# Causal attention on one core: which PSUM banks take the five groups of transposes

**Profiler page.** The page is one execution under the profiler, slowest core; times in us unless marked ns, Lnnn a source line. Parts: engine busy times, 40 slices in busy tenths (PEclk is TensorE's granted clock), DMA queues, the critical chain, the costliest instruction groups (busy, mean ns, idle before and its releaser), DMA issues.

```text
span 1252.1 us, 21979 instructions
## 1 busy us (share of the span) xinstructions
PE 1133.1 (90%) x7102; PEld 777.9 (62%) x7102; DVE 925.4 (74%) x3272; ACT 644.3 (51%) x1668; POOL 444.5 (35%) x720
## 2 busy tenths in 40 slices
PE   0967769999998849999999999999999999999997
PEld 0866625666666635666666666666666666656676
DVE  1597968999989458777777777777777878756767
ACT  0220035555555326666666666666666677654441
POOL 0426331333313024434343334444343455333310
PEclk9997988999999879999999999999999999999999
DMA  9100030000000000000000000000000000000000
GB/s 272 38 1 1 1 102 1 1 1 2 1 2 1 1 1 1 1 2 1 1 2 1 2 1 1 1 2 2 1 1 1 2 2 1 2 1 4 9 10 15
DMA packets 19952, 15.26 MB, mean 12 GB/s; under 512 B 2432, under 2 KB 18816, under 8 KB 19712
## 3 DMA queue, kind: packets, MB, share of 16 engines
q1 hardware_dynamic: 19840, 13.86, 3.8%
HBM read 12.81 MB, written 1.05 MB: 11 GB/s over the span
## 4 chain that ended last, share of the span: by engine, by line
PE 73%; DVE 14%; issue 6%; ACT 3%; POOL 3%; DMA 1%; SPq 1%; DVEq 0%; POOLq 0%
PE bank L1454 13%; PE bank L1448 12%; PE bank L1484 11%; PE bank L1405 8%; PE bank L1753 5%; PE bank L1774 4%; PE bank L969 4%; PE bank L1425 3%; PE bank L1433 3%; DVE prob L1244 2%; PE bank L954 2%; DVE xm_e L719 1%; ACT prb L1508 1%; PE bank L929 1%; PE bank L947 1%
## 5 line engine op out<-in xcount | busy, mean ns | idle before, releaser
L1534 POOL TENSOR_SCALAR prb<-prb,rnorm 128x512 f32<-128x512 f32 (+3 forms) x512 | 273.5, 555 | 374.3 <-DVE rnorm L1608 374.3
L1508 ACT ACTIVATE prb<-prb,negmax 128x512 f32<-128x512 f32 (+3 forms) x512 | 280.4, 549 | 112.9 <-DVE negmax L1590 112.9
L1590 DVE CUSTOM_DVE_ANT_0 prb<-bank,mask 128x512 f32<-128x512 f32 (+3 forms) x512 | 218.8, 484 | 23.5 <-PE bank L1448 23.5
L1454 PE MATMUL bank<-ident,prb 128*128 128x128 f32 x1280 | 170.2, 276 | 8.3 <-DVE prbT L1601 3.4
L1454 PEld LDWEIGHTS bank<-ident,prb 128*128 128x128 f32 x1280 | 138.6, 141 | 41.0 <-issue 25.7
L1448 PE MATMUL bank<-kT,qT 64*128 64x512 f32 (+3 forms) x1024 | 160.6, 451 | 0.2 <-DVE negmax L1590 0.2
L1484 PE MATMUL bank<-prbT,vv 128*64 128x512 f32 (+3 forms) x1024 | 151.9, 439 | 0.0
L1516 ACT ACTIVATE prbT<-bank 128x512 f32<-128x512 f32 x128 | 76.5, 598 | 112.9 <-PE bank L1454 112.9
L1599 DVE COPY prbT<-bank 128x512 f32<-128x512 f32 x128 | 88.5, 691 | 36.0 <-PE bank L1454 32.0
L1484 PEld LDWEIGHTS bank<-prbT,vv 128*64 128x64 f32 x1024 | 63.4, 136 | 83.1 <-issue 83.1
L1448 PEld LDWEIGHTS bank<-kT,qT 64*128 64x128 f32 x1024 | 90.7, 186 | 28.4 <-issue 11.9
(11 more groups left out here) (427 smaller groups left out, 2018.5 us busy)
## 6 DMA issues: line engine op xcount, KB each, us to landing
x<-in_x SPq DMA_DIRECT2D x2, 512.0 KB, 6.2
ew2T<-in_ew2T SPq DMA_DIRECT2D x1, 1024.0 KB, 8.4
ew<-in_ew SPq DMA_DIRECT2D x1, 1024.0 KB, 5.7
wq<-in_Wq SPq DMA_DIRECT2D x2, 512.0 KB, 5.3
wk<-in_Wk SPq DMA_DIRECT2D x2, 512.0 KB, 7.6
wv<-in_Wv SPq DMA_DIRECT2D x1, 1024.0 KB, 8.2
out<-res SPq DMA_DIRECT2D x16, 64.0 KB, 1.5
wmod<-in_wmod SPq DMA_DIRECT2D x2, 384.0 KB, 6.2
```

The costliest lines, as they stand in the source:

```text
L1454: last = T.transpose(into[:, at + (qc - kc) * P:at + (qc - kc + 1) * P], prb[j % 2][:, i, p_at[qc] + kc * P:p_at[qc] + (kc + 1) * P], iden ...
L1508: A.activation(v, v, ACT.Exp, scale=-1.0, bias=negmax[j % 2][:, place[qc], i:i + 1], accum_out=rowsum[j % 2][:, place[qc], i:i + 1]).then_ ...
L1534: last = G.tensor_scalar(v, v, rnorm[j % 2][:, place[qc], i:i + 1], 1.0, ALU.mult, ALU.mult)
L1590: V.tensor_tensor_reduce(prb[j % 2][:, i, p_at[qc]:p_at[qc] + (qc + 1) * P], s_of(j, s, i, qc), mask[:, (NT - 1 - qc) * P:S], 1.0, LARGEST ...
```

**Starting point.**

| | us |
|---|---|
| median of 3 runs | 1255.46 (1252.87 to 1256.94) |
| the profiled execution | 1253.41 |
| its span, first to last instruction | 1252.1 |
| attention, from the first transposes of unit 0 to those of unit 63 | 469 to 1108 |
| PE busy | 1133.1 (90%) |
| DVE busy | 925.4 (74%) |
| ACT busy | 644.3 (51%) |
| POOL busy | 444.5 (35%) |

**Computes.**

```python
q = (x @ Wq).reshape(B, S, 2, h, dh)      # h = 16, dh = 64, and k, v alike
s1 = where(causal, einsum('bshd,bthd->bhst', q1, k1) * scale, neg_inf)
s2 = where(causal, einsum('bshd,bthd->bhst', q2, k2) * scale, neg_inf)
a1, a2 = softmax(s1), softmax(s2)
o = einsum('bhst,bthd->bshd', a1, v1) - lam * einsum('bhst,bthd->bshd', a2, v2)
return (o.reshape(B, S, h * dh) * (1 - LAMBDA_INIT)) @ Wo
```

**Change tried.** The five groups of transposes get five banks. Part 4 stays in bank 2, part 0 in bank 3, part 1 in bank 7. Parts 2 and 3 move to banks 4 and 5 (`PAIR[0]`, the pair of step 0 of the scores), and in the last unit to banks 0 and 1. Since the claims follow the banks, PE's waits move with them. Where the mixture's first use of bank 4 and of banks 0 and 1 comes after these transposes, waits for their copies are added.

```diff
--- before.py
+++ after.py
@@ -1307,7 +1307,10 @@
         PAIR = (bank[4:6], bank[0:2], bank[2:4])
         (BK, BQ), BO, BM = PAIR[1], bank[6], bank[7]
         TURNS = (4, 0, 1, 2, 3)
-        TURN_BANK = {4: bank[2], 0: bank[3], 1: BM, 2: bank[2], 3: bank[3]}
+
+        def turn_bank(j, part):
+            last = (BK, BQ) if j == UNITS - 1 else PAIR[0]
+            return {4: PAIR[2][0], 0: PAIR[2][1], 1: BM, 2: last[0], 3: last[1]}[part]
 
         def s_of(j, s, i, qc):
             return PAIR[s][i][:, s_at[qc]:s_at[qc] + (qc + 1) * P]
@@ -1457,7 +1460,7 @@
 
             def turn(j, part):
                 T.wait_ge(at_norm, 3 * j + (2, 2, 3, 3, 1)[part])
-                into = TURN_BANK[part]
+                into = turn_bank(j, part)
                 claim(into)
                 if part in (0, 2):
                     last = turned(j, part // 2, 0, 0, into)
@@ -1513,7 +1516,7 @@
                     A.wait_ge(at_tr, 5 * j + TURNS.index(part) + 1)
                     if j:
                         A.wait_ge(at_pv, j)
-                    A.activation(prbT[:, part // 2, 0:S], TURN_BANK[part][:, :], ACT.Copy).then_inc(at_pta, 1)
+                    A.activation(prbT[:, part // 2, 0:S], turn_bank(j, part)[:, :], ACT.Copy).then_inc(at_pta, 1)
 
             def apply(j):
                 if j % 2 == 1:
@@ -1596,9 +1599,9 @@
                     if j:
                         V.wait_ge(at_pv, j)
                     if part < 4:
-                        V.tensor_copy(prbT[:, part // 2, pt_at[1]:pt_at[1] + 4 * P], TURN_BANK[part][:, :]).then_inc(at_ptv, 1)
+                        V.tensor_copy(prbT[:, part // 2, pt_at[1]:pt_at[1] + 4 * P], turn_bank(j, part)[:, :]).then_inc(at_ptv, 1)
                     else:
-                        V.tensor_copy(prbT[:, :, pt_at[2]:pt_at[2] + 2 * P], TURN_BANK[4][:, :].rearrange("p (i c) -> p i c", i=2)).then_inc(at_ptv, 1)
+                        V.tensor_copy(prbT[:, :, pt_at[2]:pt_at[2] + 2 * P], turn_bank(j, 4)[:, :].rearrange("p (i c) -> p i c", i=2)).then_inc(at_ptv, 1)
 
             def normalise(j, s):
                 V.wait_ge(at_exp, 8 * j + EXPS[s + 1])
@@ -1716,6 +1719,8 @@
             def turn(b):
                 if b == 0:
                     T.wait_ge(at_max, 8 * UNITS)
+                    T.wait_ge(at_pta, 2 * (UNITS - 1))
+                    T.wait_ge(at_ptv, 3 * (UNITS - 1))
                 T.wait_ge(mx_xhat, 2 * b + 2)
                 if free["turn"]:
                     T.wait_ge(*free["turn"])
@@ -1750,6 +1755,7 @@
                     T.wait_ge(mx_h1, HALF * b + j - 1)
                 else:
                     T.wait_ge(mx_h, 1)
+                    T.wait_ge(*((at_pta, 2 * UNITS), (at_ptv, 3 * UNITS))[j])
                 T.matmul(F01[j % 2][:, :], ew1[:, j // HC, (j % HC) * P:(j % HC + 1) * P], hTm[b % 2], start=True, stop=True).then_inc(mx_up, 1)
 
             def bias(b):
```

**Forecast.** PE was taken to set the pace, with pauses hidden in its busy time. Gains of 12.9 + 4.7 + 3.2 = 20.8 us gave 1232.6 from the profiled execution, 1234.7 from the median; forecast 1234, range 1229 to 1240.

**Effect.** Faster: a run takes 1.4% less time than it did.

The changed kernel took 1237.29 us (median of 4 runs, 1236.14 to 1240.12), the kernel before 1255.93 us (4 runs, 1252.87 to 1256.94): a ratio of 0.9856 with a 95% interval of 0.9834 to 0.9878, 18.6 us less. Compared once more (the first of the experiments), it took 1237.16 us against 1257.77: 0.9828 (0.981 to 0.9847), 20.6 us less. 1234 was forecast, with 1229 to 1240 as the range.

What follows compares the result with a forecast made beforehand.

Steps and rivals of the forecast that it cites:

- What bounds: In the steady part of the attention PE sets the pace; its stops, hidden in the busy column, are time of the kernel.
- Part 2: Transposes into bank 4 no longer wait for DVE's copy of part 4: 0.23 us per odd, 0.20 per even unit, 12.9 us.
- POOL had room: POOL's normalised values, needed by transposes of parts 2 and 3, are not late: 0.9 us to spare.
- Part 3: Transposes into bank 5 wait for ACT no more; they had no pause, so no gain by itself.
- Step 2: Scores in banks 2 and 3 stop waiting for DVE's copy of part 3: 0.08 us in 59 units, 4.7 us.
- Step 0: Scores newly wait for copies of parts 2 and 3; four tenths of a us to spare, so zero cost.
- Units 0 to 2: Early units where DVE is behind with the splits; it copies without waiting, 1.1 us a unit, 3.2 us in all.
- The end: Unit 63 and the mixture: part 2 stops waiting, but the first `widen` waits for ACT's copy; net 0, plus or minus 0.4.
- the rival without the early units: Units 0 to 2 give nothing because DVE's splits take it all: 17.6 us gained, 1237 us; chance 0.06.

Runs made afterwards that it cites:

- the first of the experiments: The changed kernel measured again with no edit, against the kernel before: 1237.16 us, ratio 0.9828, 20.6 us less.
- the banks with the old waits: The changed kernel with all its banks, but parts 2 and 3 still wait for the copies of parts 4 and 0: 1251.1 us, ratio 0.9947 to the kernel before.
- one half alone: The kernel before with only part 2 moved to bank 4 (bank 0 in the last unit), part 3 staying in bank 3: 1243.04 us, ratio 0.9883.
- part 3 alone: The kernel before with only part 3 moved to bank 5 (bank 1 in the last unit), part 2 staying in bank 2: 1249.93 us, ratio 0.9941.
- the changed kernel with one more copy: The changed kernel with DVE copying part 1 twice in every unit: 1245.97 us, ratio 0.9913; attention 7.7 us more than without the extra copy.

**Why the prediction was right.**

*What bounds.* Right: the pauses that only the starts of the matmuls showed were worth their full length, under a row with 99.5% of busy PE (563.28 of 566.02 us).

*Part 2.* Forecast 0.23 and 0.20 us in odd and even units. The unit pair went from 10.53 + 9.70 to 10.26 + 9.41 us at the median and by (565.54 - 549.10) / 28 = 0.59 us on average, against 0.43 + 0.16 = 0.59 with step 2. By the starts of the matmuls, the stretches from the first to the last transpose of units 3 to 62 became 12.7 us shorter together; 12.9 were forecast. That it was the wait and not the change of bank is shown by the banks with the old waits, and that POOL had room by the pauses not coming back.

*Part 3.* I wrote that it had no pause, so nothing by itself. That was too quick: once part 2 is early, part 3 stops 0.10 us in the even units for ACT's copy of part 0, if it stays in bank 3. Within the whole change the move prevents this, so the sum did not suffer; the price of one half alone did.

*Step 2.* 0.08 us, shown by part 3 alone: 4.1 us against 4.7. In the whole change, what units 3 to 62 lost outside their transposes is 4.7 us.

*Step 0.* Taken at zero; it is zero in the steady part, with 0.36 us of cover measured against the 0.39 read off. In unit 0 of the first profiled execution it did wait some 0.1 us.

*Units 0 to 2.* 3.2 forecast, 32.75 - 29.39 = 3.4 measured, 3.1 in the kernel that leaves them out.

*The end.* Net 0 forecast, 0.1 gained from the first transpose of unit 63 to the first `widen`.

The sum, 20.8 us, met the attention's 20.7, and term by term (12.7, 4.7 and 3.4 against 12.9, 4.7 and 3.2), so it is no luck of errors that cancel. The time was forecast 3.3 us too low. A part of that is the base: the profiled execution of before, 1253.41 us, had the shortest prelude of the eleven (469.1 us, as one other; the rest up to 474.7), and I set the forecast between that execution and the median instead of at the median. From the 1255.9 and 1257.8 us of the two comparisons the sum gives 1235.1 and 1237.0; measured were 1237.3 and 1237.2. So the base explains 1.1 us of the 3.3. The other 2.2 us did not come back in the second comparison; the first one's interval, 15.3 to 20.8 us less, just reaches the sum.

Two slips of the prediction change nothing of this. It divides 566.02 us by 28 unit pairs, though that window has 0.48 us of unit 62 in it (565.54 gives the same 20.2 us). And the rival without the early units, 17.6 us, comes to 1238 by the median, not 1237.

**What to carry to other kernels.**

A busy engine can still be waiting, as PE here, with a pause of 0.19 or 0.23 us in every unit and 562.80 of 565.54 us shown as busy: compare the starts of equal instructions in a row, not the busy share. If that engine sets the pace and no other wait stands ready to take the gap over, multiply it by the number of rounds. When several groups go through few banks, list for each the reader that frees its bank and when; give a group whose bank frees late one that has been free longest, and leave the busiest bank for the last group, by when its reader is through. Before you count one half of such a move alone, ask what the first pause was covering.

**What the runs showed of the hardware.**

From the end of DVE's copy of part 4 to the load of part 2's weights it takes 115 ns in the kernel before and 70 ns with the banks of the change and the old waits (medians of units 3 to 61). By those 45 ns the pauses differ, 0.19 and 0.23 us before against 0.15 and 0.18, though in unit 22 of both the copy begins 0.56 us before the start of part 1's last transpose. In unit 23 of the kernel before the copy ends at 706.02, in unit 23 of the other at 705.18 + 0.67 = 705.85. The loads that follow, before and with the old waits in the new banks:

```profile
706.14 0.86 PEld L1454 LDWEIGHTS bank<-ident,prb 128*128 128x128 f32 x8 [0.24 <-issue]
```

```profile
705.18 0.67 DVE L1606 COPY prbT<-bank 128x512 f32<-128x512 f32 x1
...
705.92 0.85 PEld L1457 LDWEIGHTS bank<-ident,prb 128*128 128x128 f32 x8 [0.20 <-issue]
```

The instruction on which PE waits ahead of each of these loads has its own record, 51 ns long before and 543 ns with the old waits (the times to the ns are in the trace):

```profile
L1397 PEldq EVENT_SEMAPHORE  x1: 51/51/51, 706.1 to 706.1; - x1
```

```profile
L1400 PEldq EVENT_SEMAPHORE  x1: 543/543/543, 705.4 to 705.4; - x1
```

Before, that instruction names one semaphore, DVE's. Its record runs from 706.061 to 706.112, and the load begins at 706.136; in units 3 to 61 the record begins 38 to 40 ns after the copy's end and ends 89 to 91 ns after it. With the old waits it names two, first `at_max`, a wait that in the changed kernel left no pause before part 2 (0.11 us from start to start there), then DVE's. Its record runs from 705.350 to 705.893, and the load begins at 705.918; in units 3 to 61 the record begins 494 ns or more before the copy's end and ends 44 to 46 ns after it. From the end of the record to the load it is 24 to 26 ns in both, so all of the 45 ns lie ahead of the load. They don't go with the number of semaphores: in the changed kernel with one more copy the wait instruction before step 0 of the scores names two, DVE's first, and its record begins 39 to 41 ns after the copy and ends 90 to 92 ns after it, as in the kernel before. No run changes the order of the two alone, so that the order is the reason isn't shown, nor what it would gain.

From the last transpose to the first score, where the tile's shape changes too, PE takes 0.20 us from start to start in all eleven profiles (medians of 0.202 and 0.203), against 0.11 between transposes. In the rows it is the "issue" of 0.17 us before the loads of L1448 and L1451, and no choice of banks of these runs moved it. That the shape is the reason isn't shown.

The stretch before the attention varied by 5.6 us from execution to execution with the same instructions. Two profiles that differ by less than that in their whole time say nothing; a stretch at a steady granted clock of 1.00 said it to some tenths (618.56 and, without its slow unit 0, 618.60 us for the changed kernel). The clock is at most a part of the 5.6 us: at the same instruction of DVE, 51.37 us in the kernel before, the changed kernel with one more copy was already 1.46 us later, and both had a granted clock of 1.00 up to 70 us.
